# CIN and tower kernel: the squares of tile 1 made from its base rows, and one zeroing made a tile earlier

### Which function is being tuned?

```python
e = jnp.stack([tbl_0[ids[:, 0]], ..., tbl_31[ids[:, 31]]], axis=1)      # (1024, 32, 32)
def _cin_forward(inputs, filters):        # two filters: 32*32 -> 128, 32*128 -> 128
    x0 = inputs
    prev = inputs
    outs = []
    for W in filters:
        z = jnp.einsum('bhd,bmd->bhmd', x0, prev)
        b, h, m, d = z.shape
        z = z.reshape(b, h * m, d)
        cur = jnp.einsum('bpd,pn->bnd', z, W[0])
        cur = jax.nn.relu(cur)
        prev = cur
        outs.append(cur)
    result = jnp.concatenate(outs, axis=1)
    return jnp.sum(result, axis=-1)
...
h = jnp.concatenate([z, dense_ctx], axis=1)
h = jnp.maximum(h @ W_top1 + b_top1, 0.0)     # 272 -> 512
h = jnp.maximum(h @ W_top2 + b_top2, 0.0)     # 512 -> 256
y = h @ W_top3                                # 256 -> 1
```

### Which lines change?

Tile 1's squares are made from its base rows in SBUF between the pairs of tile 0: two ScalarE squares and one VectorE subtraction after pair 3. The squares of tiles 0 to 3 from `x_four` (those of tiles 2 and 3 are used) are made after pair 9 of tile 0, not after pair 3. `stack(1)` is gone from the sync queue, so that the loads of tile 2 stand right behind that of `x_four`, and the counts of the semaphores follow. At the end, the zeroing of `wd_stack` (`split_high` 4) moves from pair 14 of tile T - 2 to pair 15 of tile T - 3, and `split_low` 4 from pair 1 to pair 3 of tile T - 1.

```diff
-SQUARES_TILE, SQUARES_AT, FIRST_SQUARES_AT = FOUR - 2, 7, 3
+SQUARES_TILE, SQUARES_AT, SECOND_SQUARE_AT = FOUR - 2, (7, 9), 3
-SPLIT_HIGH_AT = {(T - 6, 14): (0,), (T - 5, 14): (1,), (T - 4, 14): (2,), (T - 3, 14): (3,), (T - 2, 14): (4, 5),
-                 (T - 2, 15): (6,), (T - 1, 0): (7,), (T - 1, 2): (8,), (T - 1, 3): (9,), (T - 1, 5): (10,),
-                 (T - 1, 7): (11,)}
-SPLIT_LOW_AT = {(T - 5, 4): (0,), (T - 4, 4): (1,), (T - 3, 4): (2,), (T - 2, 4): (3,), (T - 1, 1): (4,),
+SPLIT_HIGH_AT = {(T - 6, 14): (0,), (T - 5, 14): (1,), (T - 4, 14): (2,), (T - 3, 14): (3,), (T - 3, 15): (4,),
+                 (T - 2, 14): (5,), (T - 2, 15): (6,), (T - 1, 0): (7,), (T - 1, 2): (8,), (T - 1, 3): (9,),
+                 (T - 1, 5): (10,), (T - 1, 7): (11,)}
+SPLIT_LOW_AT = {(T - 5, 4): (0,), (T - 4, 4): (1,), (T - 3, 4): (2,), (T - 2, 4): (3,), (T - 1, 3): (4,),
                 (T - 1, 6): (5,), (T - 1, 9): (6,)}
 ...
-                if t == 2:
-                    sp.wait_ge(squared, 2)
+                if t < 4:
+                    sp.wait_ge(squared, 2 * (t - 1))
 ...
-            stack(1)
             load(2)
 ...
                 act.wait_ge(z_lo_ready, CHUNKS * t)
+                if t == 2:
+                    act.wait_ge(stack_ready, 2)
 ...
-            def square_first(step):
+            def square_one(t, step):
 
                 if step == 0:
-                    act.wait_ge(base_in_sbuf, 1)
-                    nc.scalar.activation(x_bank[F:2 * F, :], xb[F:2 * F, 0, 0, :], ACT.Square).then_inc(squared, 1)
+                    act.wait_ge(base_in_sbuf, t + 1)
+                    if t == 1:
+                        act.wait_ge(z_ready, 2 * CHUNKS)
+                    nc.scalar.activation(x_bank[F:2 * F, :], xb[F:2 * F, t, 0, :], ACT.Square).then_inc(squared, 1)
                 else:
-                    nc.scalar.activation(z_stack[:, 0, :], xb[0:3 * F, 0, 0, :], ACT.Square).then_inc(squared, 1)
+                    nc.scalar.activation(z_stack[:, t, :], xb[0:3 * F, t, 0, :], ACT.Square).then_inc(squared, 1)
 ...
+                    if t == 0 and at == SECOND_SQUARE_AT:
+                        square_one(1, 0)
+                        square_one(1, 1)
 ...
-                    if squares_in(t) is not None and at == (FIRST_SQUARES_AT if t == 0 else SQUARES_AT):
+                    if squares_in(t) is not None and at == SQUARES_AT[t == 0]:
                         square_four(squares_in(t), t)
 ...
-            def stack_low_first():
-
-                dve.wait_ge(squared, 2)
-                nc.vector.tensor_tensor(z_stack[F:2 * F, 0, :], x_bank[F:2 * F, :],
-                                        z_stack[F:2 * F, 0, :].bitcast(F32),
+            def stack_low_one(t):
+
+                dve.wait_ge(squared, 2 * (t + 1))
+                nc.vector.tensor_tensor(z_stack[F:2 * F, t, :], x_bank[F:2 * F, :],
+                                        z_stack[F:2 * F, t, :].bitcast(F32),
                                         ALU.subtract).then_inc(stack_ready, 1)
 ...
+                    if t == 0 and at == SECOND_SQUARE_AT:
+                        stack_low_one(1)
 ...
-                    pe.wait_ge(stacked[t % 2], 48 * ((t + 1) // 2))
+                    if t == 1:
+                        pe.wait_ge(stack_ready, 2)
+                    else:
+                        pe.wait_ge(stacked[t % 2], 48 * (t // 2))
```

More of the change, by code:

```diff
@@ L488, in square_four @@
                 if n > 0:
-                    act.wait_ge(stacked[0], 48 * (FOUR * n // 2 - 1))
-                    act.wait_ge(stacked[1], 48 * (FOUR * n // 2))
+                    for par in range(2):
+                        act.wait_ge(stacked[par], 48 * (FOUR * n // 2 - 1))
                 nc.scalar.activation(sq_hi[:, :], x_four[:, :], ACT.Square).then_inc(four_squared, 1)
@@ L633, in _ @@
             high_part(0, 1)
-            square_first(0)
+            square_one(0, 0)
             high_part(0, 2)
             high_part(0, 3)
-            square_first(1)
+            square_one(0, 1)
             base_out(1, z_bank[:, :])
@@ L885, in _ @@
                 low_product(0, k)
-            stack_low_first()
+            stack_low_one(0)
             low_part(0)
```

### Where does the old version spend its time?

One profiled execution on the slowest core, in us unless ns is written; L12 is line 12 of the kernel. 1 busy time (PEld: TensorE's weight loads), 2 busy tenths in 40 slices (PEclk: granted clock), 3 DMA queues, 4 the chain that ended last, 5 costly groups with the idle time before them and its releaser, 6 DMA issues.

```text
span 1681.5 us, 29351 instructions
## 1 busy us (share of the span) xinstructions
PE 1636.0 (97%) x7213; PEld 1342.6 (80%) x7213; DVE 1540.7 (92%) x4890; ACT 1428.0 (85%) x4731; POOL 1475.9 (88%) x1158
## 2 busy tenths in 40 slices
PE   0999999999999999999999999999999999999999
PEld 0788888888888888888888888888888888888876
DVE  1799999999999999999999999999999999999995
ACT  4788888888988898888988888888888889889896
POOL 7799899998999999999899989999899997877873
PEclk9999999999999999999999999999999999999999
DMA  3222222212322222221322222221222222122100
GB/s 78 74 83 75 59 84 79 67 58 66 97 61 64 76 68 72 77 67 53 100 67 59 72 60 89 74 72 57 70 92 62 60 75 75 62 98 67 48 2 1
DMA packets 78136, 114.19 MB, mean 68 GB/s; under 512 B 11689, under 2 KB 28617, under 8 KB 77962
## 3 DMA queue, kind: packets, MB, share of 16 engines
q1 hardware_dynamic: 69770, 108.08, 19.4%
q0 software_dynamic: 8192, 4.21, 2.9%
HBM read 93.57 MB, written 6.30 MB: 59 GB/s over the span
## 4 chain that ended last, share of the span: by engine, by line
PE 95%; POOL 2%; DMA 1%; issue 1%; ACT 1%; DVE 0%; SPq 0%; ACTq 0%; DVEq 0%
PE a_bank L963 14%; PE d_bank L963 14%; PE a_bank L965 14%; PE a_bank L964 14%; PE d_bank L965 14%; PE d_bank L964 14%; PE l_bank L949 3%; PE l_bank L951 3%; PE l_bank L950 3%; POOL landing L401 2%; PE l_bank L954 1%; DMA x_four<-x_rows 0%; PE z_bank L1063 0%; ACT scaled L538 0%; SPq L315 0%
## 5 line engine op out<-in xcount | busy, mean ns | idle before, releaser
L538 ACT ACTIVATE scaled<-a_bank,e_ring 128x128 f32<-128x128 f32 x4096 | 1182.0, 396 | 203.7 <-PE a_bank L965 199.1
L814 DVE SCALAR_TENSOR_TENSOR mixed<-d_bank,e_ring,scaled 128x128 f32<-128x128 f32 x4096 | 1130.0, 340 | 80.2 <-ACT scaled L538 67.5
L405 POOL TENSOR_TENSOR pair<-mixed 128x512 f32<-128x512 f32 x512 | 660.2, 1305 | 108.7 <-DVE mixed L814 94.1
L963 PE MATMUL a_bank<-w1h,p_hi 128*128 128x512 f32 x1024 | 402.6, 393 | 3.2 <-ACT scaled L538 2.9
L963 PE MATMUL d_bank<-w1h,p_hi 128*128 128x512 f32 x1024 | 398.7, 389 | 0.6 <-DVE mixed L814 0.6
L965 PE MATMUL a_bank<-w1h,p_lo 128*128 128x512 f32 x1024 | 398.8, 389 | 0.0
L964 PE MATMUL a_bank<-w1l,p_hi 128*128 128x512 f32 x1024 | 398.8, 389 | 0.0
L965 PE MATMUL d_bank<-w1h,p_lo 128*128 128x512 f32 x1024 | 398.5, 389 | 0.0
L964 PE MATMUL d_bank<-w1l,p_hi 128*128 128x512 f32 x1024 | 398.3, 389 | 0.0
L405 POOL TENSOR_TENSOR a_sum<-pair 128x512 f32<-128x512 f32 x256 | 332.1, 1297 | 20.1
L401 POOL DMA_INDIRECT landing<-in_tbl,ids_all x256 | 245.6, 959 | 46.9 <-issue 15.1
(11 more groups left out here) (195 smaller groups left out, 1122.7 us busy)
## 6 DMA issues: line engine op xcount, KB each, us to landing
xb<-x_rows SPq DMA_DIRECT2D x310, 256.0 KB
z_stack<-sq_hi SPq DMA_DIRECT2D x126, 64.0 KB
landing<-in_tbl,ids_all POOLq DMA_INDIRECT x256, 5.0
x_rows<-x_t SPq DMA_DIRECT2D x32, 128.0 KB
x_four<-x_rows SPq DMA_DIRECT2D x16, 256.0 KB
z_stack<-sq_lo SPq DMA_DIRECT2D x63, 64.0 KB
x_rows<-x_t SPq DMA_DIRECT2D x32, 64.0 KB
landing<-in_wt SPq DMA_DIRECT2D x1, 512.0 KB, 6.3
```

The lines of the kernel that those rows point to most:

```text
L405: nc.gpsimd.tensor_tensor(out_, in0, in1, ALU.add).then_inc(pool_summed, 1)
L538: last = nc.scalar.activation(scaled[:, at % (2 * HALF), h * N:(h + 1) * N], a_bank[a_no(t, at)][:, h, :], ACT.Copy, scale=e_ring[:, t % ( ...
L814: last = nc.vector.scalar_tensor_tensor(out=mixed[:, slot, cols], in0=d_bank[d_no(t, at)][:, h, :], scalar=e_ring[:, t % (2 * TPB), field: ...
L963: nc.tensor.matmul(o, p_hi[:, par, cols], hi, start=True, stop=False)
```

### What were the times without the change?

| | before |
|---|---|
| median of three runs | 1687.47 us (1686.11 to 1687.51) |
| the profiled execution | 1683.34 us, span 1681.5 us |
| TensorE (PE) busy | 1636.0 us, 97% |
| VectorE (DVE) busy | 1540.7 us, 92% |
| ScalarE (ACT) busy | 1428.0 us, 85% |
| GpSimd (POOL) busy | 1475.9 us, 88% |
| chain that ended last | PE 95%, POOL 2%, DMA 1%, issue 1%, ACT 1% |
| granted TensorE clock | 1.0 of full speed over the whole span |

### What was predicted before the run?

The prediction took TensorE to bound the kernel from about 70 us on. Its terms, 2.9 + 0.4 - 0.4 + 0.5 = 3.4 us of gain, led to a forecast of 1683.9 us, range 1682.1 to 1686.7.

### Did it help?

Change in run time: -0.32%.

| | before | after |
|---|---|---|
| median, same chip | 1686.52 us (1684.69 to 1687.51, 7 runs) | 1681.17 us (1679.61 to 1681.25, 7 runs) |
| ratio after/before | | 0.9968, 95% interval 0.9957 to 0.9979 |
| the profiled execution | 1683.34 us, span 1681.5 us | 1679.61 us, span 1677.8 us |
| PE waits for `scaled` (ACT) / `mixed` (DVE) | 2.9 / 0.6 us | 0.3 / 0 us |

The kernel is 5.35 us faster, 1.8 us more than the 3.6 us between the forecast and the first median of before. The two profiled executions are only 3.7 us apart: the one of before was among its fastest. Six of the seven executions after lie within 0.17 us of each other, those of before are spread over 2.8 us.

The account below looks back on a forecast made before the run.

Parts of the forecast that it names:

- TensorE bounds the kernel, and what it loses in tile 0 reaches the end in full: Whole kernel: TensorE is busy in nearly every stretch from about 70 us on, so losses at both places touched count fully.
- ScalarE does two short squares in the gap and pair 4 is scaled by 62.7 us, the squares of four follow without a wait: Tile 0: two squares of some 0.5 us fill ScalarE's 3.24 us idle; TensorE wants pair 4's bank at 63.2 us.
- The gain there is 2.9 us, perhaps less a few tenths: Tile 0, after pair 3: TensorE's loss of 2.77 us, about 2.9 from start to start, is won back.
- The end brings 0.5 us: the zeroing 0.4 less 0.4, the later subtraction 0.5: Tiles T - 3 to T - 1: moved zeroing gives 0.4 us, costs about as much; later subtraction saves about 0.5.
- The way to the other side: loads behind `x_four` slow it, or the squares of four after pair 9 put ScalarE behind: Tile 0: either opens a new wait of over 4 us, ending at about 1689 us; slower had chance 0.07.
- the sum of 3.4 us: Tile 0 and the end together: 2.9 + 0.4 - 0.4 + 0.5 us gained, a few tenths more if the boundary is kinder.

### Why was the prediction wrong in its size?

The main cause of the outcome is the wait of ScalarE for the load of `x_four` (the rows of tiles 0 to 3) after pair 3 of tile 0, which stopped TensorE. It cost TensorE about 5.3 us in typical executions and is gone. With only the part in tile 0 changed the kernel took 1680.05 us against 1685.38 us, ratio 0.9968, the same ratio as with the full change (1681.17 against 1686.52 us on its chip); with the full change but the squares of four back after pair 3 it took 1686.50 against 1685.38 us, no faster than before.

- **TensorE bounds the kernel, and what it loses in tile 0 reaches the end in full.** Right. 5.45 us of difference stood between an execution of before and one with the part in tile 0 alone still in tile T - 3, and 5.3 us in the medians.
- **ScalarE does two short squares in the gap and pair 4 is scaled by 62.7 us, the squares of four follow without a wait.** Right: they start at 60.44 and 61.06 us, pair 4 is scaled by 62.71 us, and TensorE waits nowhere in tile 0.
- **The gain there is 2.9 us, perhaps less a few tenths.** This is the step that failed: a term read off one execution, with the right mechanism and the wrong size. In that execution tile 0 lost 3.1 us, in two typical ones 5.15 and 5.45 us (measured up to tile T - 3 against the kernel with only this part changed), and the medians with and without this part lie 5.3 us apart. Two things were missing. First, the wait itself varies. The load, which waits for its input to land, was issued at 57.43 us in the first profile of before and at 58.90 and 59.13 us in two others, and was used 6.50, 5.54 and 5.38 us later; from stop to start TensorE lost 2.94, 3.46 and 3.73 us. Second, in those two the granted clock fell behind the wait, with matmuls 0.43 us apart in place of 0.23 until about 70 us, which cost another 1.6 us. The first profile, at 1683.34 us, had a shorter wait and no fall; the two others took 1685.41 us, near the medians of 1685.4 to 1686.5 us. The Trainium skill, page "TensorE: Matmul & The Clock Gate", section "The HAM clock gate", has TensorE at half rate after idleness and calls the number of slow matmuls at a kernel's start variable from run to run. In these traces the half rate came behind stops in mid-kernel, and the number varied there too: none in one execution and about eight in another of the same kernel.
- **The end brings 0.5 us: the zeroing 0.4 less 0.4, the later subtraction 0.5.** This step failed too, by less. Moving only the tower's work took 1686.20 us against 1685.38 us, ratio 1.0004 (0.9995 to 1.0013): no gain. The cost of the zeroing was right: 0.48 us were lost where tile T - 2 begins. The two waits in tile T - 1, of 0.17 and 0.64 us, went away, and in the profile of the full change 0.1 us was left over. But in two other profiles with the same end part TensorE waited 1.07 and 1.08 us for VectorE in tile T - 1, and the end part cost 1.05 us. In these two VectorE's following subtraction started 0.02 us behind an addition of GpSimd and took 2.34 and 2.35 us; in the seven profiles where it started first it took 1.22 us. The prediction had no term for such a meeting. Whether the six unprofiled executions of the full change, 1.5 us slower than the profiled one, had this wait as well is open.
- **The way to the other side: loads behind `x_four` slow it, or the squares of four after pair 9 put ScalarE behind.** Neither came about. With the loads of tile 2 right behind it and the wait put back, `x_four` was used 5.67 us after its issue, within the 5.38 to 6.50 us of before, and in the full change TensorE waits nowhere in tiles 0 and 1. The order of the queue was needed rather than harmful: with the squares of four merely moved to pair 6, the loads of tile 2 came late and only 1.5 us was won; with those loads put ahead of the copy, the copy came late, TensorE stood for 6.04 us, and the kernel was 2.1 us slower than before. Taking tile 1's squares from its base removes the copy, and so both.

The range ended at 1682.1 us, 0.9 us above the result. The forecast was laid around one profile of before that was 4.1 us faster than the median beside it (1683.34 against 1687.47 us), and that distance was a sign that the profile left something out; 2.1 to 2.4 us of it are what tile 0 cost more in typical executions, and the rest is not explained by any run. Against the profile of before alone the sum of 3.4 us looks good, as the profiled execution of the full change was 3.7 us faster. But that agreement says nothing of the medians, since each of the two executions was faster than all the others of its kernel in that comparison.

### What carries over to other kernels?

Where a profiled execution is clearly faster than the kernel's median, its wait for a DMA is one draw, and what it cost may be less than the usual. Price such a wait as a range, add what TensorE may lose in clock behind it, and expect the spread of the times to go with it. The length of the wait alone does not give the cost: a profile with a stop of 2.42 us and the fall of the clock lost 4.3 us in tile 0, one with 2.77 us and no fall 3.1 us. Before a consumer is only moved later, follow what else stands behind it in its queue: here two transfers were due within a few microseconds, each order made one late, and only the change that took one of them away kept the gain. Light work moved between crowded places at the end, a zeroing and a subtraction, gave back what it saved, and in two of three profiles 1 us more, with another instruction slowed there behind one of GpSimd's. After such a move, read also the instructions that stand next to it.

### What did the runs show of the hardware?

A short stop can cost TensorE more than its length. Behind stops of 2.42, 3.29 and 3.57 us matmuls of 512 columns ran 0.43 us apart from the first on, the lower level of 1.2 GHz, behind one of 3.54 us from the fifth on, and the stretch of 5 us showed a granted clock of 0.66 to 0.79. Behind a stop of only 1.83 us they slowed from the fifth or sixth on; behind a stop of 2.77 us in another execution they ran 0.23 us apart from the second on. So the length of the stop alone does not tell. Behind 6.04 us the slow stretch lasted from 79.52 to about 85 us, with a granted clock of 0.50 from 80 to 85 us.

A copy issued 0.6 us later, but behind the row loads, was waited for until 79.52 us. The Trainium skill, page "DMA: Bandwidth & Descriptors", section "Queues, rings and completion order", says that each DMA engine takes up its descriptors in the order of their ring; this run agrees, with 6.04 us of wait where the other order had none.

VectorE's 16x1024 subtraction and GpSimd's 128x512 addition, started within 0.04 us of each other, did not run side by side in any of nine profiles, by the profile's rows. Where VectorE was first it took 1.22 us, and two additions of GpSimd took 3.71 to 3.74 us; where GpSimd was first its addition took 1.29 us and the subtraction 2.34 or 2.35 us.

The writes of `x_rows` were issued by about 55.7 us in every profile, and the load that waits for their landing was issued between 57.43 and 59.34 us. With the wait on TensorE's path the times of the kernel before were spread over 3.7 us (1683.35 to 1687.08 us in 28 runs); without it six runs lay within 0.22 us, and with it put back eleven were spread over 4.1 us. So most of the spread came with this wait. The profiles of before account for 2.4 us of it, between 3.09 and 5.45 us lost in tile 0.
